# Three steps of an attention body with one unread TensorE product each

**Profile.** How to read it: one execution, slowest core, us unless ns; L and a number is a source line. 1 busy time by engine, 2 the same in 40 slices (tenths; PEclk the granted TensorE clock), 3 DMA queues, 4 the chain that set the end, 5 groups by cost and what they waited for, 6 DMA issues and landing times.

```text
span 1348.7 us, 25794 instructions
## 1 busy us (share of the span) xinstructions
PE 1167.5 (87%) x8581; PEld 1058.4 (78%) x8581; DVE 740.8 (55%) x2073; ACT 474.5 (35%) x1019; POOL 440.5 (33%) x475
## 2 busy tenths in 40 slices
PE   1767999999999999999999999996960899999991
PEld 1656888887988888888888788786760889999991
DVE  4286444665656556565664665565542445555554
ACT  0433434344344344344343343341310233333330
POOL 5450212233523522632632632433513111111120
PEclk9877889699699589599698788787655999999996
DMA  8401000000000000000000000000006811111138
GB/s 181 93 24 48 4 1 9 2 9 13 16 4 16 18 1 18 18 0 18 18 0 18 18 0 9 15 5 10 19 9 150 230 39 38 41 41 41 41 82 234
DMA packets 62949, 52.26 MB, mean 39 GB/s; under 512 B 29072, under 2 KB 57221, under 8 KB 62870
## 3 DMA queue, kind: packets, MB, share of 16 engines
q1 hardware_dynamic: 42003, 35.90, 10.5%
q0 software_dynamic: 11024, 12.83, 3.6%
q10 hardware_dynamic: 9842, 2.57, 1.0%
HBM read 32.69 MB, written 18.48 MB: 38 GB/s over the span
## 4 chain that ended last, share of the span: by engine, by line
PE 49%; issue 24%; DMA 9%; POOL 8%; DVE 6%; ACT 2%; ACTq 1%; DVEq 1%; SPq 0%; POOLq 0%
PE s_pair L1553 9%; PE bank L1501 8%; PE s_pair L1565 7%; PE bank L1491 5%; PE bank L1374 5%; POOL score L752 4%; DMA r_d<-h_keep 3%; PE bank L1521 3%; PE s_pair L1420 3%; PE s_pair L1416 2%; POOL xs_d L762 2%; DMA y_d<-y_row,xt 1%; DVE txt_h L1028 1%; ACTq L820 1%; PE bank L1539 1%
## 5 line engine op out<-in xcount | busy, mean ns | idle before, releaser
L752 POOL TENSOR_TENSOR score<-score,smax 96x384 f32<-96x384 f32 x192 | 158.3, 827 | 276.9 <-DVE smax L1173 275.2
L1501 PE MATMUL bank<-v,eT 96*96 96x65 f32 (+1 forms) x1536 | 201.5, 277 | 6.3 <-DVE z L1184 6.3
L1501 PEld LDWEIGHTS bank<-v,eT 96*96 96x96 f32 x1536 | 195.7, 212 | 8.2 <-ACT eT L920 6.5
L920 ACT COPY eT<-bank 96x384 f32<-96x384 f32 x192 | 91.3, 475 | 216.1 <-PE bank L1491 216.0
L1553 PE MATMUL s_pair<-xT,w_now 96*128 96x128 f32 (+1 forms) x1296 | 155.4, 276 | 3.2 <-DVE w_now L487 1.8
L1553 PEld LDWEIGHTS s_pair<-xT,w_now 96*128 96x128 f32 (+1 forms) x1296 | 153.5, 192 | 3.9 <-DVE xT L1264 3.9
L1491 PE MATMUL bank<-ident,score 96*96 96x96 f32 x768 | 125.6, 298 | 17.7 <-ACT score L924 17.7
L806 POOL DMA_INDIRECT y_d<-y_row,xt x54 | 51.9, 961 | 238.8 <-DVE y_row L1287 238.8
L1565 PE MATMUL s_pair<-w_now,hidT 128*128 128x192 f32 x648 | 114.5, 327 | 0.0
L1491 PEld LDWEIGHTS bank<-ident,score 96*96 96x96 f32 x768 | 80.9, 148 | 40.2 <-issue 16.7
L924 ACT ACTIVATE score<-score 96x384 f32<-96x384 f32 x192 | 100.3, 523 | 27.3 <-POOL score L752 27.2
(11 more groups left out here) (238 smaller groups left out, 2070.4 us busy)
## 6 DMA issues: line engine op xcount, KB each, us to landing
experts_w<-in_L_ffn_w SPq DMA_DIRECT2D x16, 576.0 KB
xt<-xs_d SPq DMA_DIRECT2D x54, 97.0 KB, 1.9
r_d<-h_keep SPq DMA_DIRECT2D x8, 279.0 KB
txt_d<-txt_h SPq DMA_DIRECT2D x22, 84.0 KB, 1.7
h_in<-txt_d SPq DMA_DIRECT2D x8, 231.0 KB
last_r<-r_d SPq DMA_DIRECT2D x3, 576.0 KB, 8.3
last_ya<-y_d SPq DMA_DIRECT2D x3, 576.0 KB, 8.9
last_yb<-y_d SPq DMA_DIRECT2D x3, 576.0 KB, 7.6
```

The source lines that it names most:

```text
L752: pool.tensor_tensor(score[:, at], score[:, at], smax[:, at].unsqueeze(2).broadcast_to([SL, UH, SL]), ALU.subtract).then_inc(s["shifted"], 1)
L920: act.copy(eT[:, k % 2, :], t_bank[0:SL, 0:UH * SL]).then_inc(s["et_out"], 1)
L1501: ins = pe.matmul(z_bank[0:SL, h * w:(h + 1) * w], eT[:, k % 2, at * SL:(at + 1) * SL], v[:, g, u * UH + h, :], start=True, stop=True)
```

**Timings so far.**

| what | value |
|---|---|
| median of 3 runs | 1354.81 us (1353.59 to 1357.55) |
| the profiled execution, time | 1350.52 us |
| its span in the trace | 1348.7 us |
| mean granted TensorE clock, share of full speed | 0.843 |
| TensorE products busy | 1167.5 us, 87% of the span |
| TensorE weight loads busy | 1058.4 us, 78% |
| VectorE busy | 740.8 us, 55% |
| ScalarE busy | 474.5 us, 35% |
| GpSimd busy | 440.5 us, 33% |

**Task.**

```python
h = concat(tok(x), txt(...))                     # (32, 93, 192)
h = h + attn(layernorm(h))                       # 12 heads of 64, causal, output W_O
h = h + ffn(layernorm(h))                        # below
# inside attn, and with 12 heads of 16 and no mask inside ffn:
scores = einsum('bqhe,bkhe->bhqk', q, k) * scale
pattern = softmax(scores)
z = einsum('bhqk,bkhe->bqhe', pattern, v)
out = einsum('bqhe,hed->bqd', z, W_O) + b_O
# then in ffn: two experts of eight for each row
for e in range(8):
    res += cw[:, e:e+1] * (gelu(h2 @ w1[e] + b1[e]) @ w2[e] + b2[e])
```

**Change tried.** A helper `keep_busy` is added on TensorE. It multiplies `wo`, two of its six parts side by side (384 columns over 128 rows), by the identity into the first 384 columns of `t_bank`. Nobody reads what it writes, and the turning of unit 0 writes over it later. It is called once in each of the first three steps of every body, behind the scores of the step. In the first step TensorE waits beforehand until all fills of bank 2 (`t_bank`) by the front have been read; so far that wait, with those for the three other banks, stood ahead of the first turning in step 3, where it still stands.

```diff
@@ -1400,6 +1400,10 @@
                         evacuated(pe, b, *other)
                 return g_bank[bank]
 
+            def keep_busy(pairs):
+
+                pe.matmul(t_bank[:, 0:pairs * D], ident[:], wo[:, 0:pairs, :].rearrange("p a b -> p (a b)"), start=True, stop=True)
+
             def scores(b, k):
 
                 kind, g, u = b.units[k]
@@ -1480,6 +1484,10 @@
                 for step in range(b.steps):
                     if step < len(b.units):
                         scores(b, step)
+                    if step < LAG_T:
+                        if step == 0:
+                            pe.wait_ge(s["fill_free2"], b.bank_fills_before[2] + len(b.front) // RING)
+                        keep_busy(2)
                     k = step - LAG_T
                     if 0 <= k < len(b.units):
                         if k == 0:
```

**Estimate beforehand.** The prediction took TensorE to bound the attention bodies, at half clock for half of each. Gains of 24 us (bodies 0 and 1), 20 (2 to 7) and 5 (body 8), less 4 of delay, made 45 us: 1309 us, between 1272 and 1350.

**After the run.** Run time went down by 0.82%.

| | before | changed |
|---|---|---|
| median, 20 runs of each | 1357.59 us (1352.25 to 1369.02) | 1349.80 us (1333.53 to 1366.97) |
| ratio, with its 95% interval | | 0.9918 (0.9893 to 0.9943) |
| the profiled execution | 1350.52 us | 1353.35 us |
| its mean granted clock | 0.843 | 0.855 |
| TensorE at half clock, start of the first steps to the last attention work | 309 us | 256 us |

The change makes the kernel 0.8% faster, where 3.4% was forecast. The ratio compares the fast executions of each kernel alone and leaves out those more than 1.5% above its fastest, which is why it is not the quotient of the two medians (0.994).

What follows compares the result with a forecast made beforehand.

Steps and rivals of the forecast that it cites:

- that the clock would hold: Attention steps: with the first gaps filled, full clock holds in bodies 0 and 1; in some of bodies 2 to 7 it falls.
- the sum: Whole kernel: 24 us in bodies 0 and 1, 20 in bodies 2 to 7, 5 in body 8, less 4: 45 us.
- the scatters' pace: First eight units of bodies 2 to 7: GpSimd paces at 2.38 us, TensorE some 1.65 at full clock, 2.85 at half.
- What a held clock is worth: Bodies 0 and 1 win half of 21 and 27 us; in bodies 2 to 7, 27 to 30 us become about 22.
- The cost of the products: First three steps: about 0.69 us each, 2.1 us in gaps of about 1.3; delay about 0.5 us, 4 over the bodies.
- The way to a slower time: Second turning: remaining 1.3 us gap drops the clock in every body, only the delay stays, about 1359 us; slower had chance 0.13.

**Why the prediction was wrong.**

The prediction said 1309 us (1272 to 1350), 45 us less than before. Measured in 20 runs each, the median went from 1357.6 to 1349.8 us, and the ratio is 0.992. The direction was right, and for the reason given: the products kept the clock up for longer. The size was four to six times too large.

**The main cause of what was measured.** Each attention body began its steps at full clock with TensorE idle between scores and turnings, and TensorE then ran at half clock until the first output products. The three products fill the first 4 us of the steps; in the body read closely TensorE was busy for 4.00 us of the first 4, against 2.69 us before. The clock then falls 8 to 13 us into the steps where it fell at 3 to 6 us: it is postponed and does not hold. The postponement took the time at half clock in the bodies from 309 to 256 us in the profiled pair, and the nine stretches of steps from 442.9 to 432.9 us together. In bodies 2 to 7 the output products came after 28.1 us on average, against 28.8 us before, though 2.5 to 7.5 us more of that ran at full clock. In those microseconds GpSimd, which puts a scatter behind each of the first eight units, let a unit through every 2.4 us, against 2.8 to 2.9 us for a unit at half clock, and the first turning came 1.0 us later.

**The step that failed: that the clock would hold,** in bodies 0 and 1 as a condition of the sum, and in half of the others. It fell in all nine, so 44 of the 49 us of gain in the sum (24 in bodies 0 and 1, 20 in bodies 2 to 7) had lost their ground, though not all of their worth.

What it takes to hold it was measured by four variants. "Three" are the products of the change; "further" is one more product of 192 columns in each step from the first turning to the first output products; "late" means that GpSimd scatters in the steps 8 to 15 and not in the first eight. Last scores are timed from the body's first ones.

| variant | whole kernel | last scores, bodies 2 to 6 (mean) | last scores, body 7 |
|---|---|---|---|
| before | 1357.6 us | 55.7 us | 55.5 us |
| three | 1349.8 | 54.7 | 53.2 |
| three, further | 1354.0 | 56.8 | 47.9, clock held |
| late alone | 1344.5 | 54.0 | 53.1 |
| three, late | 1329.2 | 52.8 | 43.7, clock held |
| three, further, late | 1294.3 | 46.5, clock held | 46.3, clock held |

Body 7 differs from bodies 2 to 6 in that VectorE has no next group to normalise in step 6. With three and further products that is where the clock fell in bodies 2 to 6, 14.5 to 16 us in, at or just behind a wait of TensorE of 0.7 to 1.0 us. The normalisation took 2.6 to 2.7 us there, beside a scatter, and 1.24 us in body 1, which has no scatter, no such wait, and held its clock. With further products and late scatters it took 1.24 us everywhere, the wait was gone, and the clock held in all eight bodies from 0 to 7. So the early scatters are shown as what keeps the further products from paying: these are worth 2 points of the ratio without them and nothing with them. Their pace by itself is the smaller part, 1.6 us in body 7 (47.9 against 46.3 us) where bodies 2 to 6 lost 10.2 us each with the clock; that the wait brought the clock down there is read from where it fell, and no run removes the wait alone. The forecast saw the scatters' pace and not the normalisation.

Why the clock falls at 8 to 13 us with the three products alone is not shown. Body 1 has no scatter and a single wait of 0.47 us, and it fell at 8.5 us; in the kernel with late scatters the same instructions of body 1 fell at 14.5 us. In that kernel body 6 fell at 8.8 us and body 7 held, though their steps ran nearly alike until then. So the steps' own instructions do not settle it alone.

**What a held clock is worth** was nearly right in bodies 2 to 7: the forecast was 5 to 8 us a body, and body 7 won 7.6 us where it held with early scatters, further products included. It was too large in bodies 0 and 1, where half of 21 and 27 us was counted. Body 0, with the three products alone, won 6.7 us in one execution in which its clock held (last scores at 20.8 against 27.5 us); body 1 won 8.3 us with further products (46.4 against 54.7 us). By the prediction's own 1.65 and 2.85 us a unit, full clock saves 42% of such a stretch and not half.

Nor did holding it in three bodies make a faster kernel. With three and further products the time at half clock in the bodies was 101 us less than before, and the kernel took 1354.0 us: the steps took 18.6 us less, the stretches between them 19.7 us more, with 31 us more at half clock, for a reason that stays open. In the bodies where the clock fell, each further product was paid at half clock, 3.6 to 4.1 us a unit against 2.8 to 2.9 us.

**The cost of the products** was sized at 0.69 us each, from the front's products, and 0.5 us a body; its own terms, 2.1 us in gaps of 1.3 us, give 0.8 us. They hold TensorE for 0.85 us each; the first turning came at 4.6 us instead of 3.6 us, the second at 6.2 instead of 5.9 us. So 1.0 us was lost at the first turning, and all but 0.3 us of it was made good at the second. That term was about right.

**Unforeseen: the body without units.** It too issues the three products, at half clock and ahead of the counts for the experts' tables. They came 2.1 us later behind the product for the rows' ranks. No run leaves out those three alone.

**The way to a slower time**, the 1.3 us gap ahead of the second turning letting the clock fall as before, did not happen as stated: the clock did fall in every body, but later than before. The gap shrank to 0.55 us, because the products delay the first turning and the scores behind it by 1.0 us, while the exponential for the second turning came only 0.3 us later.

**Left open.** The experts' stretch, 7.6 us longer in the changed profiled execution, is not explained by the change. From 15 us behind the last scores to the end, seven profiled executions (the kernel before, the changed one and five variants) took 353 to 362 us: the two without products in the body that has no units 353.3 and 356.8 us, the five with them 355.2 to 362.1 us. That leaves room for the 2 us of cost and for some scatter of the clock in the experts, which can hide the gain in any single pair. The slower kernel with the products cut to 32 of the 128 rows and 96 of the 128 outputs (1361.9 us, 0.5% more than before) does not settle what the products must be like: in part they ran beside the scores and so did not fill the same time.

**What to carry to other kernels.**

Filler products that raise TensorE's clock pay where it then stays up until the next dense work; a fall that they only postpone brought 0.8% here, and filler that runs on behind the fall costs twice. So follow the steps up to the next dense work and look for every wait, and for side work of other engines that makes it: here one scatter on GpSimd and one normalisation on VectorE together made a wait of 1 us that neither the filler nor the forecast had counted. Measure, too, how fast the engines behind TensorE let units through at full clock. Leaving filler out of iterations that have no work to protect would save 2.1 us here by the trace; no run shows it.

**What the runs showed of the hardware.**

- The clock fell although TensorE was nearly always busy. In body 1 of the changed kernel, which scatters nothing, its only idle time in the steps ahead of the fall was 0.47 us, and the fall came 8.5 us in. Up to the output products, for 18.5 us, it stayed at 1.2 GHz, and TensorE had no idle time to show: its work was products over 32, 64 and 96 rows, 96 columns or fewer each. It was back at 2.4 GHz 1.6 us behind the output products, which took 4 us over 128 rows and 192 columns. The Trainium skill, "TensorE: Matmul & The Clock Gate", Part 1, says that the default state is throttled and that activity releases it; the trace agrees as to direction, but in this stretch being busy without a gap did not bring the clock back.
- One product of 192 columns over 128 rows in each unit from the first turning to the first output products, 0.59 us of some 2.0 us, went with 2.4 GHz from the first scores past the last in eight bodies, once the scatters were late and no wait of 0.2 us or more stood in those steps. With the three products alone and late scatters, bodies 0 and 7 held 2.4 GHz past their last scores too, body 0 across a wait of 1.01 us.
- VectorE's normalisation of four blocks of 96x192 took 1.24 us in steps without scatters and 2.56 to 2.73 us where GpSimd scattered beside it (both in the kernel with further products and early scatters, bodies 1 and 2 to 6).
- A product over 32 rows and scores over 32 rows started 0.01 us apart (538.74 and 538.75 us), so a thin product does not hold back the scores behind it as a whole one does, by 0.85 us.
